# Chunk statistics, turns and copies in another order in a linear-attention and feed-forward kernel on eight cores

### What is the reference?

```python
# x is (4, 4096, 1024) float32; all weights are 1024 x 1024
h = layernorm(x)
r = sigmoid(h @ Wr.T);  k = h @ Wk.T;  v = h @ Wv.T
scale = exp(t * log(sigmoid(decay)))             # t = 0..4095
state = cumsum(k * v / clip(scale, 1e-10), axis=1) * scale
y = rmsnorm(r * state) * ln_w
x = x + y @ Wo.T
h2 = layernorm(x)
x = x + h2 @ W.T + b + h2 @ (up_aux @ (lora_up @ (lora_down @ down_aux))).T
```

### What was edited?

Four things. In the own stage the statistics of chunks 24 to 31 move ahead of the gate and of the V product, and the turn of a chunk moves from before V to between V and R. In the prefix stage ScalarE copies the turned chunks first and normalises last in each step. Chunks 0 and 1 are loaded as two halves of 64 rows, one by SyncE's queue and one by ScalarE's, the constants go behind chunk 2, and the first weights and chunk 4 wait for chunk 1's half. TensorE makes 32 products on a tile of zeros at the start instead of 24.

```diff
+        d_xh = [sem(f"d_xh{k}") for k in range(2)]
...
 (sync_program)
-            e.dma_start(out=cst[:], in_=cst_h).then_inc(d_cst, 16)
-            x_load(0)
+            for c in range(2):
+                e.dma_start(out=x_tile(c)[0:64], in_=x_pre[c * 128:c * 128 + 64, :]
+                            ).then_inc(x_sem(c)[0], 16)
             e.dma_start(out=ident[:], in_=id_h).then_inc(d_id, 16)
             x_load(2)
-            e.wait_ge(d_x[0], 16)
+            e.dma_start(out=cst[:], in_=cst_h).then_inc(d_cst, 16)
+            e.wait_ge(d_x[1], 16)
             x_load(4)
...
 (tensor_program)
-            for _ in range(24):
+            for _ in range(32):
                 e.matmul(bank(0), warm[:, 0:128], warm[:], start=True, stop=True)
...
                 proj(bank(6), WK, m, 4 + b).then_inc(p_k, 1)
-                if own_chunk(i) is not None:
-                    turn(own_chunk(i))
                 if i >= 1:
                     e.wait_ge(v_uv, 16 + i)
                 proj(bank(7), WV, m, 4 + b).then_inc(p_v, 1)
+                if own_chunk(i) is not None:
+                    turn(own_chunk(i))
...
 (vector_program, stats)
+                if c < 2:
+                    e.wait_ge(d_xh[c], 16)
...
                 e.scalar_tensor_tensor(kp_own(i), e_own(i), 1.0, bank(6),
                                        ALU.min, ALU.mult).then_inc(v_uk, 1)
+                if b <= 1 and m % 2 == 0:
+                    stats(24 + i // 2)
                 if i > done:
                     gate(done)
                     done += 1
...
                         low_rank(k)
-                if b <= 1 and m % 2 == 0:
-                    stats(24 + i // 2)
...
 (scalar_program)
-            x_load(1)
+            for c in range(2):
+                e.dma_start(out=x_tile(c)[64:128], in_=x_pre[c * 128 + 64:c * 128 + 128, :]
+                            ).then_inc(d_xh[c], 16)
             x_load(3)
...
             for n in range(NP):
-                if n == 8:
-                    evacuate(15)
-                normalise(8 + n)
+                for c in turns_of(n):
+                    evacuate(c)
                 if n + 2 < NP:
                     decay_prefix(n + 2)
-                if n != 8:
-                    for c in turns_of(n):
-                        evacuate(c)
+                normalise(8 + n)
...
 (gpsimd_program)
-            e.wait_ge(d_x[0], 16)
+            e.wait_ge(d_x[1], 16)
             weights(WK, Wk_h, 0, d_wk)
```

### What did one profiled run look like?

One profiled execution on the slowest core, in us unless ns is written; L12 is line 12 of the kernel. 1 busy time (PEld: TensorE's weight loads), 2 busy tenths in 40 slices (PEclk: granted clock), 3 DMA queues, 4 the chain that ended last, 5 costly groups with the idle time before them and its releaser, 6 DMA issues.

```text
span 507.8 us, 7321 instructions; the slowest of 8 cores (505.7 to 507.8 us)
## 1 busy us (share of the span) xinstructions
PE 452.0 (89%) x2380; PEld 218.0 (43%) x2380; DVE 304.6 (60%) x526; ACT 166.2 (33%) x182; POOL 105.5 (21%) x170
## 2 busy tenths in 40 slices
PE   6699998999976966967969697999999999998996
PEld 2464444444432322323434343444444444444553
DVE  2748554545545645646546473765766776676676
ACT  1785445253344222223141514113113212312141
POOL 1751102466670011010101111010010011101220
PEclk9599999999999888979989898999999999999999
DMA  7999425577844233130102020211221421121114
GB/s 234 206 222 193 127 85 107 121 172 182 186 149 127 78 124 102 66 124 28 56 2 83 1 83 1 84 43 41 85 72 53 124 85 25 58 84 43 43 41 167
DMA packets 15957, 49.59 MB, mean 98 GB/s; under 512 B 2202, under 2 KB 2202, under 8 KB 15920
## 3 DMA queue, kind: packets, MB, share of 16 engines
q1 hardware_dynamic: 9072, 31.51, 19.3%
q0 software_dynamic: 6272, 15.52, 15.0%
q10 hardware_dynamic: 576, 2.10, 1.3%
HBM read 47.32 MB, written 8.39 MB: 110 GB/s over the span
## 4 chain that ended last, share of the span: by engine, by line
PE 75%; DVE 8%; issue 6%; ACT 4%; POOL 3%; DMA 2%; DVEq 0%; ACTq 0%; POOLq 0%; SPq 0%
PE PS L345 46%; PE PS L472 11%; PE PS L492 10%; PE PS L318 4%; ACT lnc L769 2%; PE PS L337 2%; DVE bn L566 2%; DMA XT<-x_pre 2%; DVE bn L567 2%; POOL rs L899 1%; PE PS L454 1%; PE PS L329 1%; POOL nb L902 1%; ACT lnT L777 1%; DVE KP L719 1%
## 5 line engine op out<-in xcount | busy, mean ns | idle before, releaser
L345 PE MATMUL PS<-lnT,WV 128*128 128x512 bf16 x496 | 126.5, 406 | 0.0
L345 PE MATMUL PS<-lnT,WK 128*128 128x512 bf16 x496 | 115.6, 380 | 3.0 <-ACT lnT L777 3.0
L803 ACT ACTIVATE TH<-PS 128x512 f32<-128x512 f32 x32 | 19.1, 598 | 187.8 <-PE PS L345 187.8
L345 PEld LDWEIGHTS PS<-lnT,WV 128*128 128x128 bf16 x496 | 50.5, 104 | 60.3 <-issue 12.8
L345 PEld LDWEIGHTS PS<-lnT,WK 128*128 128x128 bf16 x496 | 47.8, 98 | 62.8 <-issue 6.9
L769 ACT ACTIVATE lnc<-XT,nb,rs 128x1024 bf16<-128x1024 f32 x27 | 33.5, 1240 | 97.0 <-POOL nb L902 97.0
L318 PE MATMUL PS<-ident_t,lnc 128*128 128x128 bf16 x256 | 23.8, 250 | 44.8 <-ACT lnc L769 40.1
L345 PE MATMUL PS<-lnT,WR 128*128 128x512 bf16 x256 | 62.2, 387 | 0.0
L472 PE MATMUL PS<-WO,yT 128*128 128x512 bf16 x256 | 57.9, 379 | 0.0
L492 PE MATMUL PS<-WF,ln2T 128*128 128x512 bf16 x256 | 57.7, 379 | 0.0
L719 DVE TENSOR_TENSOR KP<-KP,PS 128x512 f32<-128x512 f32 x32 | 22.0, 687 | 56.9 <-PE PS L345 56.7
(11 more groups left out here) (98 smaller groups left out, 431.5 us busy)
## 6 DMA issues: line engine op xcount, KB each, us to landing
XT<-x_own SPq DMA_DIRECT2D x18, 512.0 KB, 5.8
XR<-x_own SPq DMA_DIRECT2D x14, 512.0 KB, 3.9
out<-X SPq DMA_DIRECT2D x14, 512.0 KB, 2.7
XT<-x_pre SPq DMA_DIRECT2D x10, 512.0 KB, 8.6
X<-WfT POOLq DMA_DIRECT2D x8, 512.0 KB, 3.9
WK<-WkT POOLq DMA_DIRECT2D x8, 256.0 KB, 14.4
WV<-WvT POOLq DMA_DIRECT2D x8, 256.0 KB, 16.3
WR<-WrT POOLq DMA_DIRECT2D x8, 256.0 KB, 5.2
```

Of the source, the lines that this page charges most:

```text
L345: ins = e.matmul(psum, W[:, m * 1024 + kc * 128: m * 1024 + (kc + 1) * 128], lnT[:, o:o + 512], start=(kc == 0), stop=(kc == 7))
L803: e.activation(out=TH[i % 2][:], in_=bank(0), func=AF.Tanh, scale=0.5).then_inc(a_th, 1)
```

### How fast was the old version?

| | before |
|---|---|
| median of 3 runs | 510.08 us (509.37 to 510.1) |
| the profiled execution | 509.65 us |
| its span, slowest core | 507.8 us (cores 505.7 to 507.8) |
| mean granted TensorE clock, every core | 0.953 |
| TensorE busy | 452.0 us (89%) |
| VectorE busy | 304.6 us (60%) |
| ScalarE busy | 166.2 us (33%) |
| GpSimd busy | 105.5 us (21%) |

### What was expected?

The prediction took TensorE's wait for normalised chunks as the bound. From 510 us it took 47 (own stage), 3 (copy of chunk 22) and 3 (start), giving 457 us, range 451 to 469 us.

### What happened to the run time?

Faster: a run takes 10.0% less time than it did.

The changed kernel takes 459.13 us (median of 4 runs, 458.88 to 459.35) against 510.09 us before: ratio 0.8996, 95% interval 0.8971 to 0.902. The profiled execution has a span of 457.6 us on its slowest core, which is core 4; before it was core 1. The medians leave out a few executions in which the cores of one die had a lower granted clock and took longer (574.8 us for the kernel before, with means of 0.81 to 0.85 on that die).

The account below looks back on a forecast made before the run.

Parts of the forecast that it names:

- The own stage: Turns of chunks 24 to 31: 34 us of waits plus 16 us of slow work, less 3 us left, gives 47 us.
- The slow products behind each wait: Own stage, behind each turn's wait: transposes, V and R slow by about 2 us per turn, 16 us in all.
- What would remain: Own stage: VectorE nearly full in the first block, turns waiting 0.7 us in the second; 3 us left for both.
- The copy of chunk 22: Between prefix and own stage: TensorE's 3.0 us wait goes, as the copy no longer stands behind normalisation 23; 3 us.
- The start: Chunk 0 lands some 4 us earlier, first turn at about 11.8 us instead of 14.65; 3 us gained.
- The route to a slower kernel: Early statistics hold VectorE's scan and bank 7 back in every even step, 1.9 us sixteen times, some 515 us; slower 0.02.

### Why was the prediction right?

The prediction said 457 us, and 459.13 was measured, against 510.09 before. The main cause is the one that it named: TensorE stood at the transposes of eight chunks for 34.4 us and ran slowly behind these waits, and the two moves in the own stage took nearly all of that away. With nothing but the statistics moved ahead and the transposes moved behind V, the kernel took 465.67 us instead of 510.65. The terms of the sum, one by one:

- **The own stage, forecast at 47 us, got 47.5 us shorter** (171.9 to 124.4 us). In each pair of steps VectorE took the statistics of the next own chunk last, and TensorE stood at the chunk's transposes for 3.7 to 5.1 us, eight times. Not all of the 47.5 us comes from the two moves: by themselves they gave 45.0 us, 2 us less than forecast, and 1.7 us of the rest are slow first products behind the wait for a copy, which the prefix copies took away. (Of the 40.1 us that TensorE waited for normalised chunks, the prediction put all but these 34 at the start; 4.6 us lie there and 1.1 us in the prefix.)
- **The slow products behind each wait, forecast at 16 us, were 14.8 us.** That is what the transposes, V and R behind the eight waits took beyond 0.61, 1.89 and 1.89 us each; after one wait of 4.4 us V took 2.94 us. That this is the granted clock was only read from the trace in the prediction. A kernel with 128 products of zeros in the waiting time shows it: it still waits for the same chunks and takes 495.8 us instead of 510.65, with V at 1.89 us and a clock of 1.00. The Trainium skill, page "TensorE: Matmul & The Clock Gate", section "Part 1: The HAM clock gate", states two levels of this clock, 1.2 GHz when the engine has been idle and 2.4 GHz when it has been busy; the rows agree, with stretches at 0.50 in the start (20 to 25 us) and 1.00 in the own stage after.
- **What would remain, forecast at 3 us, was 3.3 us**: in block 1 the transposes of three chunks wait 1.16, 0.62 and 0.62 us for the normalised chunk, as ScalarE has a second normalisation ahead of it (0.7 each was forecast), and V waits 0.9 us for VectorE at the end of block 0.
- **The copy of chunk 22, forecast at 3 us, gave that, and the prefix copies gave more than was counted.** The prediction took only the 3.0 us wait between prefix and own stage. That ScalarE copies first also took away three waits inside the prefix, 2.0 us, and the first own K and V no longer start with a slow clock, 1.7 us. By the difference between two kernels that differ only in these copies, they are worth some 6.4 us.
- **The start (chunks 0 and 1 in halves on two queues, the constants later, more warm-up products), forecast at 3 us gained, gained none.** The step that failed is that an earlier first turn would move all that follows by the same time. Chunk 0 did land 4 us earlier and the first transposes did start 3.2 us earlier. But on the slowest core the first V weights, though issued 2.9 us earlier, landed 15.4 us after their issue instead of 7.6, and the product by them began 1.8 us later than before. The DMA engines are busy all through the first 36 us in both kernels (7.8 to 7.9 MB at 216 to 220 GB/s), so the likely reason is that what comes earlier pushes something else later; this is argued and not shown. TensorE also stayed at half clock to 30 us instead of 25. With the start put back the kernel took 457.97 us against 458.94 in the same call, too near to show a loss, but a gain of 3 us is ruled out. Which of the start's four edits costs what was not tried.

So three terms were off: some 3 us too much for the start, 2 us too much for the own stage's two moves and some 3.5 us too little for the copies. That they nearly cancel, to within 2 us, is luck.

The route to a slower kernel (statistics ahead of V make VectorE late with the PSUM bank that V writes to, in every even step) did not come about: TensorE waited for VectorE there only once, 0.9 us, where VectorE's low-rank additions had waited 1.65 us for weights. Elsewhere in that block VectorE was busy for some 10.3 us of the 12.1 us of two steps. The price put on this route, some 515 us, was also miscounted: the statistics are taken in eight steps and not in sixteen, and 8 x 1.9 us on top of 510 are 525 us.

### What carries over to other kernels?

Count a wait of TensorE at more than its length: here eight waits of 34 us in all cost some 15 us more in slow products behind them, and filling the time with products of zeros is a cheap test of how much of a stage is clock. Two moves that cover the same wait, one by an earlier producer and one by a later consumer, are to be costed together (32.1 and 17.5 us alone, 45.0 together). In a stretch where the DMA engines are full, look at what lands later before counting on a tile that is brought forward: here chunk 0 landed 4 us earlier, the first V weights landed 4.9 us later, and nothing was gained.

### What did the runs show of the hardware?

- The clock behind a wait is not given by the wait's length alone. On the slowest cores of the kernels with only the statistics or only the transposes moved, no wait up to 1.70 us had a slow product behind it. Behind 1.97 us R took 2.99 us; of two waits of 2.08 us one had R at 1.89 and one at 2.89; of two of 2.69 us one had 1.89 and one 3.07; behind 3.12 us R took 1.89, behind 3.39 us 3.62. With only the statistics moved, V took 1.89 us behind a wait of 2.39 us and 2.74 behind one of 2.35. In the kernel before, all eight, from 3.7 us on, had a slow V behind them.
- With eight cores at 95% of TensorE busy the granted clock was 1.00 in every stretch of the slowest core from 34 to 410 us. The same page and section of the Trainium skill states a peak-current limiter that takes a die to 13/16 of the clock once three of its cores run dense matmuls; the profiled execution of the changed kernel doesn't show it, with means of 0.983 to 0.989 on all cores, and for the executions that the medians count the measurement decides.
- One GpSimd operation on 128 values, usually 0.26 us, took 1.25 to 1.28 us four times in the profile of the changed kernel, each time beside a VectorE scan that began within 0.02 us of it (at 153.24, 219.60, 238.80 and 258.12 us). The second time ScalarE was free and waited 0.51 us for it, and the wait of TensorE behind that is the longest of the three, 1.16 us against 0.62; the last two times ScalarE was still busy with other work.
